# The chain of index operations of a gathered graph layer: three pieces to a substep instead of two, ending at substep 6 instead of 10

## The chip, the cores and the metric

The kernel runs on one core of one Trainium2 chip. The metric is the device time of one execution in microseconds. The engines are TensorE (PE, with its weight loads as PEld), VectorE (DVE), ScalarE (ACT), GpSimd (POOL) and SyncE (SP); each works through its own instructions in order, and they wait for each other by semaphores.

## The reference, cut to what matters

Two graph layers run over 8 batches of 2048 nodes with 256 channels, on one adjacency matrix. The first layer takes, for each node, the first 25 neighbours by index, gathers their normalised rows, and takes the maximum; the second is an attention over all neighbours with 4 heads.

```
scores = jnp.where(A != 0, -jnp.arange(N), -inf)
vals, idx = jax.lax.top_k(scores, 25)
feats = X[idx]                      # 25 rows of 256 per node
agg = feats.max(axis=2)
x = x + relu(concat([X, agg]) @ W + b)
...
attention = softmax(where(adj == 0, NEG, leaky_relu(e_src + e_dst)))
x = x + layernorm(relu(attention @ h + bias) + h)
```

## The kernel before, in words

The nodes are cut into 128 tiles of 128 rows (16 to a batch), and the attention into 128 units: one head of four tiles of rows, against all 16 column tiles. Everything runs in one software pipeline that is written out by hand. Each engine has the same double loop, over steps `j` and, in each, 16 substeps `s`, and at each place issues whatever is due there. So the order of the work on an engine is the order of this loop, and a due piece that isn't ready holds up all that stands behind it on that engine.

In step `j`, with `i = j + 1`, the work on these tiles and units meets:

- Tile `i`: SP has loaded its adjacency, ACT makes its mask (L1014), PE transposes it (L880), and at substep 13 PE packs the neighbours into 256 groups of eight bits, `kps` (L900).
- Tile `i - 1`: DVE finds its first 25 neighbours. This is the chain of index operations, `first_neighbours` (L534 to L577), in 21 pieces numbered 0 to 20. Pieces 0 and 1 make a key for each group; 2 to 8 are four rounds of MAX8 (L551), which finds the eight largest, with a MATCH_REPLACE8 (L549), which removes them, between rounds; 9 to 12 turn the groups found into 200 candidates; 13 to 19 are four rounds of the same (L573, L570) on the candidates; 20 writes the index `idx` (L576) and releases POOL by `idx_ok`. Each piece waits until the one before it has completed (`top.ready()`). There are two buffers of `idx`.
- The same tile, on POOL (L513 to L525): after `idx_ok` it issues 25 indirect DMAs of 128 rows of 1 KB from the table in HBM into `gath`, in three groups of 8, 8 and 9. A group waits until DVE has reduced the tile before it in the same group's buffer (`red_ok`).
- Tile `i - 2`: DVE reduces each group of gathered rows to their maximum, in two halves (`take_max`, L579 to L586, TENSOR_REDUCE): group 0 at substeps 4 and 5, group 1 at 9 and 10, group 2 at 14 and 15. The first half of a group waits until all its gathers have landed.
- Tile `i - 3`: PE multiplies by the layer's weights, DVE adds the residual at substep 7 (`residual_norm`, L601) and takes statistics (up to L615), ACT normalises, PE projects, SP stores x1 (L391, after L601).
- Unit `j - 20`: for each substep ACT makes `rb` (L1092, up to four ahead of DVE), DVE takes its minimum with the mask into `gt` (`unit_edges`, L706, the first thing in a substep, up to seven ahead of PE), and PE multiplies (L946). The units behind it are finished in `unit_rows` (L716 to L773) at substeps 0, 1 and 4 to 7.

Two stretches differ. In the first 14 steps there are no units; there DVE, ACT and SP also build the table of normalised rows for all batches, in quarters: SP loads `x0` (L458), DVE takes statistics two substeps later (L625, at substeps 2 and 10), and its result four substeps on (L638) lets ACT make the rows, which SP stores before it loads the next quarter. And once in a batch, for 16 substeps, DVE and ACT make the batch's attention values (`values`, L688, L692, L695); those steps are called the batch boundary below.

DVE's loop calls the pieces of one substep in this order: the table's quarters, `unit_edges`, the first part of the chain, a piece of `unit_rows`, late pieces of the unit before, `residual_norm`, the second part of the chain, a piece of `unit_rows`, `take_max`, the factors and values. Which pieces are due where stands in small tables (L776 to L780); `TOP` is the chain's.

Of the kernel before, what the change touches and what calls it, by code (L numbers as in the profile page):

```python
# [84 lines left out]
def free(eng, sem, n):  # L85

    if n > 0:
        eng.wait_ge(sem, n)


def over(ap, axis, shape):

    return ap.unsqueeze(axis).to_broadcast(shape)


def graph_layers(nc, x, adj, w0, b0, w1, a_src, a_dst, bias1, gamma1, beta1, c_ident, c_bits, c_base, c_bit, c_ofs, out):
    with ExitStack() as ctx:
# [184 lines left out]
        def tile_at(k):  # L282

            return k if 0 <= k < NB else None

        def unit_at(u):

            return u if 0 <= u < UNITS else None
# [11 lines left out]
        def table_quarter(j, s, offset):  # L300

            g = j * NT + s - offset
            if g < 0:
                c, rest = divmod(g + NT, NT // NQ)
            else:
                c, rest = divmod(g, NT // 2)
                c += NQ
            return c if rest == 0 and 0 <= c < B * NQ else None
# [36 lines left out]
        def whole_run(block):  # L345
# [182 lines left out]
            def _(dve):  # L528
# [5 lines left out]
                def first_neighbours(k, piece):  # L534
                    top.ready()
                    if piece == 0:

                        dve.wait_ge(keys_ok, k + 1)
                        top.done(v.scalar_tensor_tensor(key[:], kps[:, 0:NG], 0.0, base[:], ALU.is_gt, ALU.mult))
                    elif piece == 1:  # L540

                        v.tensor_tensor(key[:], key[:], kps[:, 0:NG], ALU.add).then_inc(bytes_ok, 1)
                        dve.wait_ge(bytes_ok, k + 1)
                    elif piece < 9:

                        r, replace = divmod(piece - 2, 2)
                        eight = k32[:, 8 * r:8 * r + 8]
                        if replace:
                            top.done(v.match_replace(out=key[:], in_to_replace=eight, in_values=key[:], imm_value=0.0))  # L549
                        else:  # L550
                            top.done(v.max(eight, key[:]))  # L551
                    elif piece == 9:
                        top.done(v.tensor_copy(ki[:], k32[:, 0:S]))
                    elif piece == 10:

                        v.tensor_scalar(b8[:], ki[:], 8, 3, ALU.logical_shift_right, ALU.logical_shift_left)
                        top.done(v.tensor_tensor(an[:], over(ki[:], 2, [P, S, GB]), over(bitc[:], 1, [P, S, GB]),
                                                 ALU.bitwise_and))
                    elif piece == 11:
                        top.done(v.tensor_tensor(cand[:].rearrange("p (s g) -> p s g", s=S), over(b8[:], 2, [P, S, GB]),  # L560
                                                 over(ofsc[:], 1, [P, S, GB]), ALU.subtract))
                    elif piece == 12:

                        top.done(v.scalar_tensor_tensor(cand[:], an[:].rearrange("p s g -> p (s g)"), 0.0,
                                                        cand[:], ALU.is_gt, ALU.mult))
                    elif piece < 20:
                        r, replace = divmod(piece - 13, 2)
                        eight = c32[:, 8 * r:8 * r + 8]
                        if replace:
                            top.done(v.match_replace(out=cand[:], in_to_replace=eight, in_values=cand[:], imm_value=0.0))  # L570
                        else:
                            free(dve, idx_ok, k)
                            top.done(v.max(eight, cand[:]))  # L573
                    else:

                        v.tensor_scalar(idx[k % 2][:], c32[:, 0:S], -1.0, float(k // NT * ROWS + N), ALU.mult, ALU.add)\  # L576
                         .then_inc(idx_ok, 1)  # L577
# [40 lines left out]
                def norm_quarter(c, piece):  # L618

                    r = rs0[c % 2]  # L620
                    quarter.ready()
                    if piece == 0:
                        dve.wait_ge(x0_in[c % 2], (c // 2 + 1) * 16)
                        for t in range(Q):
                            ins = v.bn_stats(st0[:, t, :], x0[c % 2][:, t, :])  # L625
                        quarter.done(ins)
                    elif piece == 1:
                        free(dve, x0_norm, c)
                        for t in range(Q):
                            ins = v.bn_aggr(mv0[:, t, :], st0[:, t, :])  # L630
                        quarter.done(ins)
                    elif piece == 2:
                        v.tensor_copy(r[:], mv0[:, :, 1]).then_inc(x0_var, 1)
                    elif piece == 3:
                        dve.wait_ge(x0_root, c + 1)
                        quarter.done(v.reciprocal(r[:], r[:]))
                    else:
                        v.scalar_tensor_tensor(nm0[c % 2][:], mv0[:, :, 0], -1.0, r[:], ALU.mult, ALU.mult)\  # L638
                         .then_inc(x0_norm, 1)
# [133 lines left out]
                        v.tensor_tensor(o, f1[:], o, ALU.add).then_inc(unit_done, 1)  # L773


                TOP = {s: (2 * s, 2 * s + 1) for s in range(0, 10)} | {10: (20, None)}  # L776
                ROWS_AT = {4: (0, 1), 5: (2, 3), 6: (4, 5), 7: (6, 7), 12: (8, None)}
                LATE = {0: 10, 1: 11, 4: 12, 5: 13, 6: 14}
                NORM = {7: (0,), 8: (1,), 9: (2,), 11: (3,), 12: (4,)}
# [15 lines left out]
                def attention_weights():  # L795

                    dve.wait_ge(weight_in, 16 * 9)
                    for k in range(2):
                        w = r1[:, k, 0:C].rearrange("p (h e) -> p h e", h=H)
                        for j, a in enumerate((asrc, adst)):  # L800
                            link(v.tensor_tensor(wa_tmp, w, a, ALU.mult))
                            link(v.tensor_reduce(r1[:, k, C + H * j:C + H * j + H], wa_tmp, AX_X, ALU.add))
                    dve.sem_inc(r1_ok, 1)
# [15 lines left out]
                for j in STEPS:  # L819
                    i = j + 1  # L820
                    for s in range(NT):
                        for piece in range(5):
                            c = table_quarter(j, s, 2 + piece)
                            if c is not None:
                                norm_quarter(c, piece)
                        if j == 1 and s == 8:
                            attention_weights()
                        ta, tb = TOP.get(s, (None, None))
                        ra, rb_ = ROWS_AT.get(s, (None, None))
                        u0, u1, u2 = (unit_at(j - EDGES - d) for d in range(3))  # L830
                        if u0 is not None:
                            unit_edges(u0 * NT + s)
                        if tile_at(i - 1) is not None and ta is not None:
                            first_neighbours(i - 1, ta)
                        if u1 is not None and ra is not None:
                            unit_rows(u1, ra)
                        if u2 is not None and s in LATE:
                            unit_rows(u2, LATE[s])
                        for piece in NORM.get(s, ()):
                            if tile_at(i - 3) is not None:  # L840
                                residual_norm(i - 3, piece)
                        if tile_at(i - 1) is not None and tb is not None:
                            first_neighbours(i - 1, tb)
                        if u1 is not None and rb_ is not None:
                            unit_rows(u1, rb_)
                        if tile_at(i - 2) is not None and s in MAXES:
                            take_max(i - 2, *MAXES[s])
                        if tile_at(i - 2) is not None and s in (11, 15):
                            whole_max(i - 2, s // 15)
                        b = batch_at(j, FACTORS)  # L850
                        if b is not None and s in (3, 6, 8, 9):
                            factors(b, (3, 6, 8, 9).index(s))
                        for piece, offset in ((2, 2), (1, 1), (0, -1)):
                            if value_at(j, s, offset) is not None:
                                values(value_at(j, s, offset), piece)
                    if i % NT == 0 and NT <= i <= NB:
                        whole_checks(i // NT - 1)
# [515 lines left out]
```

## Time and profile before

| | us |
|---|---|
| median of 3 runs (lowest to highest) | 4906.81 (4904.48 to 4912.36) |
| profiled execution | 4906.79 |
| its span, first to last instruction | 4904.0 |
| DVE busy in the span | 4126.5 (84%) |
| PE busy | 3446.7 (70%) |
| POOL busy | 3150.8 (64%) |
| ACT busy | 2943.3 (60%) |

An engine's busy time is the time in which its instructions ran; waits and the issue of DMAs by SP are not in it. In the rows below L706 is line 706 of the kernel, `a<-b,c` names what an instruction writes and reads without buffer numbers, and times on the left of a timeline are microseconds from the start of the span. An idle time stands with what ended it behind an arrow; "issue" is idle time that no recorded wait explains.

### The profile page before, as it was taken

What the parts mean: (1) busy time and instruction counts of PE and PEld (TensorE: products, weight loads), DVE (VectorE), ACT (ScalarE), POOL (GpSimd) and SP (SyncE); (2) the same over time, 40 slices, a digit from 0 to 9 for tenths busy, and PEclk for the clock granted to TensorE, in tenths of its full rate; (3) what the DMA queues carried; (4) which work ended last, traced back from release to release, by engine and by line L of the source; (5) the groups of instructions that cost most, each with busy time, mean ns of one, the idle gap of its engine ahead of it and who ended that gap; (6) DMA issues with size and microseconds to landing.
All of it is one profiled execution on the core that took longest, in us unless ns stands there. A gap on an engine that the chain in (4) does not pass through costs nothing. (4 is left out here: it accounts for less than half of the span.)

```text
span 4904.0 us, 142828 instructions
## 1 busy us (share of the span) xinstructions
PE 3446.7 (70%) x56348; PEld 3059.3 (62%) x56348; DVE 4126.5 (84%) x9990; ACT 2943.3 (60%) x7050; POOL 3150.8 (64%) x3204
## 2 busy tenths in 40 slices
PE   1232338777677867777688777777687877787898
PEld 0121227766677756776577666767577766677798
DVE  4666679888988999888988899888988899887666
ACT  3333236666666666666666666666666666665776
POOL 3666776777677776777677766777677766775000
PEclk9555559998899989999799988999799998999899
DMA  6777777777677776777677776777677776776221
GB/s 190 206 214 209 192 196 184 208 200 196 173 202 200 194 198 185 199 198 204 166 197 201 198 192 180 207 204 196 175 196 201 202 197 182 203 195 145 62 80 29
DMA packets 427907, 901.35 MB, mean 184 GB/s; under 512 B 77401, under 2 KB 242914, under 8 KB 427234
## 3 DMA queue, kind: packets, MB, share of 16 engines
q0 software_dynamic: 153600, 419.64, 38.5%
q1 hardware_dynamic: 273634, 472.57, 29.8%
q8 instruction: 444, 7.27, 0.6%
q14 instruction: 229, 1.88, 0.1%
HBM read 757.15 MB, written 134.75 MB: 182 GB/s over the span
## 5 line engine op out<-in xcount | busy, mean ns | idle before, releaser
L522 POOL DMA_INDIRECT gath<-table,idx x3200 | 3150.6, 985 | 1355.6 <-issue 939.3
L1092 ACT ACTIVATE rb<-srcb,kd 128x512 bf16<-128x512 f32 x2048 | 1438.4, 717 | 1116.4 <-DVE gt L706 1107.2
L585 DVE TENSOR_REDUCE part<-gath 128x128 f32<-128x1024 f32 (+1 forms) x768 | 1527.3, 1991 | 428.9 <-DMA gath<-table,idx 421.9
L946 PE MATMUL acc<-val,gt 128*128 128x130 bf16 x24576 | 1748.1, 231 | 100.9 <-DVE gt L706 88.2
L946 PEld LDWEIGHTS acc<-val,gt 128*128 128x128 bf16 x24576 | 1591.6, 103 | 197.3 <-DVE gt L706 116.7
L706 DVE TENSOR_TENSOR gt<-rb,maskq 128x512 bf16<-128x512 bf16 x2048 | 842.7, 419 | 102.4 <-ACT rb L1092 48.5
L962 PE MATMUL macc<-val,maskq 128*128 128x65 bf16 x24576 | 854.0, 195 | 29.5 <-issue 27.9
L962 PEld LDWEIGHTS macc<-val,maskq 128*128 128x128 bf16 x24576 | 817.3, 99 | 34.1 <-issue 33.6
L880 PE MATMUL tps<-identb,mask_h 128*128 128x128 bf16 x2048 | 183.9, 242 | 428.2 <-ACT mask_h L1014 427.7
L880 PEld LDWEIGHTS tps<-identb,mask_h 128*128 128x128 bf16 x2048 | 138.4, 108 | 470.2 <-ACT mask_h L1014 455.7
L890 PE MATMUL kps<-w_sb,hT 128*128 128x256 f32 x1024 | 310.8, 456 | 2.0 <-ACT hT L1006 1.5
L1024 ACT ACTIVATE mT<-tps,minus 128x1024 bf16<-128x1024 bf16 x256 | 281.0, 1098 | 34.7 <-PE tps L880 34.5
L918 PE MATMUL cps<-r,h1T 128*128 128x264 f32 x512 | 196.4, 518 | 144.6 <-ACT h1T L1038 144.0
L1014 ACT ACTIVATE mask_h<-adj_h,minus 128x1024 bf16<-128x1024 int32 x256 | 290.4, 1134 | 0.0
L910 PE MATMUL cps<-ident,h 128*128 128x128 f32 x256 | 62.9, 332 | 315.7 <-ACT h L1034 314.9
L1078 ACT CAST val<-flat 128x520 bf16<-128x520 f32 x256 | 156.9, 618 | 204.9 <-DVE flat L692 162.6
L869 PE MATMUL cps<-ident,hx 128*128 128x128 f32 x256 | 66.1, 348 | 301.0 <-DVE agg L594 276.9
L890 PEld LDWEIGHTS kps<-w_sb,hT 128*128 128x128 f32 x1024 | 222.4, 228 | 38.5 <-ACT hT L1006 2.5
L869 PEld LDWEIGHTS cps<-ident,hx 128*128 128x128 f32 x256 | 30.0, 164 | 322.9 <-DVE agg L594 297.9
L910 PEld LDWEIGHTS cps<-ident,h 128*128 128x128 f32 x256 | 28.1, 154 | 325.5 <-ACT h L1034 325.5
L918 PEld LDWEIGHTS cps<-r,h1T 128*128 128x128 f32 x512 | 112.1, 243 | 187.9 <-ACT h1T L1038 172.5
L551 DVE MAX8 k<-key 128x8 f32<-128x256 f32 x512 | 214.6, 419 | 1.2
(132 smaller groups left out, 3864.7 us busy)
## 6 DMA issues: line engine op xcount, KB each, us to landing
adj_h<-adj SPq DMA_DIRECT2D x256, 512.0 KB
maskT_d<-mT SPq DMA_DIRECT2D x128, 512.0 KB
maskq<-maskT_d SPq DMA_DIRECT2D x128, 512.0 KB
gath<-table,idx POOLq DMA_INDIRECT x3200
srcb<-src_d SPq DMA_DIRECT2D x128, 256.0 KB
hp_d<-hps SPq DMA_DIRECT2D x128, 130.0 KB
hpl<-hp_d SPq DMA_DIRECT2D x128, 130.0 KB
hq<-hp_d SPq DMA_DIRECT2D x32, 520.0 KB
```

The costliest lines, as they stand in the source:

```text
L522: pool.indirect_dma_start(out=gath[g][:, i, :], out_offset=None, in_=table[0:(b + 1) * ROWS], in_offset=bass.IndirectOffsetOnAxis(ap=idx[k ...
L551: top.done(v.max(eight, key[:]))
L585: v.tensor_reduce(part[:, g, c], gath[g][:, :, c].rearrange("p s c -> p c s"), AX_X, ALU.max)\
L706: v.tensor_tensor(gt[n % D][:].rearrange("p (t r) -> p t r", t=Q), rb[n % DR][:].rearrange("p (t r) -> p t r", t=Q), maskq[q % 2][:, :, jt ...
L880: ins = turn(tps[:, i * P:(i + 1) * P], mask_h[hf][:, i * P:(i + 1) * P], identb[:])
L890: mm(o, hT[:, i, :], w0_sb[:, i, :], start=(i == 0), stop=False)
L918: mm(cps[:, 0:W1N], h1T[:, i, :], r1[:, i, :], start=(i == 0), stop=(i == 1))
L946: ins = mm(o, gt[n % D][:, t * P:(t + 1) * P], val[:, jt * H + h, part, :], start=(jt == 0 and part == 0 and t % 2 == 0), stop=(jt == NT - ...
L962: ins = mm(macc[:, t * w:(t + 1) * w], maskq[q % 2][:, t, jt, :], val[:, jt * H + h, part, E + 1:V], start=(t == 0 and jt == 0 and part == ...
L1014: a.activation(mask_h[hf][:], adj_h[hf][:], ACT.Square, bias=minus1[:, 0:1], scale=4.0, accum_out=chk[k // NT % 2][:, 0, m % (2 * NT):m % ...
L1024: a.activation(mT[k % 2][:, hf * (NT // 2):(hf + 1) * (NT // 2), :].rearrange("p t r -> p (t r)"), tps[:], ACT.Sign, bias=minus1[:, 0:1], ...
L1092: a.activation(rb[n % DR][:], srcb[h % 2][:], ACT.Relu, bias=kd[b % 2][:, jt, h:h + 1], scale=BIG).then_inc(relu_ok, 1)
```

## The change

The table of the chain gets three pieces to a substep, for substeps 0 to 6, instead of two for substeps 0 to 9 and one at 10. Two of the three are called where the first was called (right after `unit_edges`, one behind the other), and the third where the second was. Nothing else is changed: the pieces, their order and their waits are the same.

```diff
-                TOP = {s: (2 * s, 2 * s + 1) for s in range(0, 10)} | {10: (20, None)}
+                TOP = {s: ((3 * s, 3 * s + 1), (3 * s + 2,)) for s in range(0, 7)}
...
-                        ta, tb = TOP.get(s, (None, None))
+                        ta, tb = TOP.get(s, ((), ()))
...
-                        if tile_at(i - 1) is not None and ta is not None:
-                            first_neighbours(i - 1, ta)
+                        if tile_at(i - 1) is not None:
+                            for piece in ta:
+                                first_neighbours(i - 1, piece)
...
-                        if tile_at(i - 1) is not None and tb is not None:
-                            first_neighbours(i - 1, tb)
+                        if tile_at(i - 1) is not None:
+                            for piece in tb:
+                                first_neighbours(i - 1, piece)
```

## Rows read from the trace of the kernel before

**Rows 1.** The page, busy time of each engine (share of the span), instructions.

```profile
PE 3446.7 (70%) x56348; PEld 3059.3 (62%) x56348; DVE 4126.5 (84%) x9990; ACT 2943.3 (60%) x7050; POOL 3150.8 (64%) x3204
```

**Rows 2.** Waits of the whole run: total us, times, longest.

```profile
DVE part L585 <- DMA gath<-table,idx: 421.9, 94, 12.3
POOL gath L522 <- DVE idx L576: 404.7, 99, 64.4
```

**Rows 3.** Busy us by stretch: PE, PEld, DVE, ACT, POOL; clock, DMA share, GB/s.

```profile
65.20:501.20 436.00, 125.16 (x648) 81.83 (x648) 297.34 (x761) 136.78 (x298) 290.36 (x307) 0.61 0.75 208
525.10:681.30 156.20, 55.66 (x283) 36.69 (x283) 108.85 (x239) 40.69 (x85) 118.39 (x125) 0.57 0.73 191
2484.40:2815.80 331.40, 266.32 (x4413) 236.44 (x4413) 292.92 (x709) 214.25 (x530) 244.76 (x252) 0.92 0.74 195
2879.40:2998.30 118.90, 73.58 (x938) 65.69 (x939) 116.00 (x269) 78.01 (x179) 72.85 (x68) 0.73 0.63 160
```

**Rows 4.** Groups on POOL, ordinary stretch 2484.4 to 2815.8: busy, mean ns, idle before.

```profile
L522 POOL DMA_INDIRECT gath<-table,idx x252 | 245.3, 974 | 86.8 <-issue 73.4 <-DVE idx L576 12.2 <-DVE part L585 1.2
```

**Rows 5.** Groups on DVE, the same stretch (ten steps).

```profile
L585 DVE TENSOR_REDUCE part<-gath 128x128 f32<-128x1024 f32 (+1 forms) x60 | 120.0, 2000 | 35.8 <-DMA gath<-table,idx 35.4 <-issue 0.4
```

**Rows 6.** DVE's timeline, one ordinary step: start, us, instruction, idle before.

```profile
2508.54 2.15 DVE L585 TENSOR_REDUCE part<-gath 128x128 f32<-128x1152 f32 x1
...
2527.50 0.42 DVE L706 TENSOR_TENSOR gt<-rb,maskq 128x512 bf16<-128x512 bf16 x1
2527.83 0.09 DVE L570 MATCH_VALUE_LOAD cand<-c,cand 128x8 f32 x1
...
2528.17 0.42 DVE L742 TENSOR_TENSOR f<-f,bias_b 128x256 f32<-128x256 f32 x1
...
2528.84 0.36 DVE L573 MAX8 c<-cand 128x8 f32<-128x200 f32 x1
2529.12 0.41 DVE L745 SCALAR_TENSOR_TENSOR f<-f,hq 128x256 f32<-128x256 f32 x1
...
2534.09 0.37 DVE L576 TENSOR_SCALAR idx<-c 128x25 uint32<-128x25 f32 x1
...
2537.19 0.74 DVE L706 TENSOR_TENSOR gt<-rb,maskq 128x512 bf16<-128x512 bf16 x2
2543.75 2.11 DVE L585 TENSOR_REDUCE part<-gath 128x128 f32<-128x1152 f32 x1 [5.81 <-DMA gath<-table,idx]
```

**Rows 7.** POOL's timeline: last gathers of two tiles, first after a boundary.

```profile
2536.01 0.95 POOL L522 DMA_INDIRECT gath<-table,idx  x1 [0.30 <-issue]
...
2868.07 1.46 POOL L522 DMA_INDIRECT gath<-table,idx  x1 [0.30 <-issue]
...
2998.55 0.94 POOL L522 DMA_INDIRECT gath<-table,idx  x1 [16.83 <-DVE idx L576]
```

**Rows 8.** DVE's timeline at a batch boundary and one step after it.

```profile
2879.39 2.08 DVE L585 TENSOR_REDUCE part<-gath 128x128 f32<-128x1152 f32 x1 [9.96 <-DMA gath<-table,idx]
...
2998.11 0.17 DVE L576 TENSOR_SCALAR idx<-c 128x25 uint32<-128x25 f32 x1
...
3030.59 0.17 DVE L576 TENSOR_SCALAR idx<-c 128x25 uint32<-128x25 f32 x1
```

**Rows 9.** Groups on DVE, table stretch 65.2 to 501.2 (12 steps).

```profile
L585 DVE TENSOR_REDUCE part<-gath 128x128 f32<-128x1024 f32 (+1 forms) x72 | 139.2, 1948 | 46.5 <-DMA gath<-table,idx 43.1 <-issue 3.3
L625 DVE BATCH_NORM_STATS2 st<-x 128x6 f32<-128x256 f32 x96 | 33.8, 413 | 81.8 <-DMA x<-x 81.7
```

**Rows 10.** DVE's timeline, table stretch: a piece and the next of the chain.

```profile
267.42 0.36 DVE L573 MAX8 c<-cand 128x8 f32<-128x200 f32 x1
267.82 0.09 DVE L570 MATCH_VALUE_LOAD cand<-c,cand 128x8 f32 x1
```

**Rows 11.** SP's timeline, DMA issues of the ordinary step of rows 6.

```profile
2528.95 0.34 SPq L391 DMA_DIRECT2D x_d<-hx  x1
...
2533.00 0.32 SPq L387 DMA_DIRECT2D maskT_d<-mT  x1
```

## Prediction

> **What bounds the kernel now.** The profiled execution took 4906.79 us (span 4904.0 and 2.8 around it), the median of the runs shown (4906.81), so a saving in the span comes off 4906.8. The page's busy shares come first: DVE 84%, PE 70%, POOL 64% [rows 1]. No engine looks full, but the POOL share misleads: its gathers are issued with a gap that is not counted as busy. In the ordinary stretch 252 gathers took 974 ns each, and 241 gaps of 73.4 us together (0.30 each) lie between them [rows 4]. A tile's 25 gathers so take 25 x (0.974 + 0.305) = 31.9 us of POOL at least.
>
> The second view is the list of waits: over the run DVE waited 421.9 us for gathers to land, and POOL 404.7 us for DVE's index [rows 2]. Two engines that wait for each other are bound by a loop, not by either. The third is the table by stretch [rows 3]: the table stretch (12 tiles, POOL and DVE both with room), the fill (125 gathers in 156.2 us, 1.25 each: POOL without a pause), the ordinary steps (331.4 us for 252 gathers, so 32.9 us per tile against POOL's 31.9) and the batch boundary, where DVE is busy for 116.0 of 118.9 us and POOL then idles 16.8 us for one index [rows 7].
>
> The fourth, DVE's timeline, shows the loop in an ordinary step [rows 6]. Third-group maxima begin at 2508.54; the next index is written at 2534.09, 25.6 us later. POOL ends its last gather at 2536.01 + 0.95 = 2536.96 [rows 7], and DVE, ready at 2537.93 (2537.19 + 0.74), gets the landing at 2543.75: 6.8 us after POOL's end, a wait of 5.81. So landing, 25.6 us of DVE, 31.9 us of POOL and 6.8 us of landing make two steps: 64.3 / 2 = 32.1. Where the landing is late (POOL ends at 2868.07 + 1.46, DVE is let go at 2879.39: 9.9 us [rows 7, 8]) they make 67.4 / 2 = 33.7. The mean of 32.9 lies between.
>
> **The change, part by part.** *Fewer DVE instructions or more?* The same 21 pieces, in the same order, with the same instructions; the gathers, too, are the same 25 a tile. Work: 0.
>
> *More exposed dependences.* A piece waits for the one before it. In the ordinary step a MAX8 lets an independent instruction start 0.28 us after it (2528.84 to 2529.12 [rows 6]); in the table stretch, where the next piece follows at once, that is 0.40 (267.42 to 267.82 [rows 10]). A pair back to back costs 0.12. Before, with units running, two pairs stand so (4-5 and 6-7); after, nine: one in each of substeps 0, 1, 4, 5, 6, two in 2 and 3. Seven more are 0.84 us of DVE a step. The ordinary step without its wait for gathers is (331.4 - 35.8) / 10 = 29.6 us [rows 3, 5]; it becomes 30.4, still under POOL's 31.9. POOL covers it there; at the boundary nothing does. [...]
>
> *The index comes earlier.* From the edge of substep 7 to the index DVE needs 2534.09 - 2527.50 = 6.6 us [rows 6]. Seven pieces leave that part for substeps 0 to 6: three match-replaces (0.34: 2527.83 to 2528.17), three MAX8 (0.28) and the index's 0.08, 2.0 together [rows 6]. From landing to index: 25.6 - 6.6 + 2.0 + 0.84 = 21.8. The loop becomes (31.9 + 6.8 + 21.8) / 2 = 30.3, and with the late landing of 9.9 it is 31.8: both under 31.9. **POOL's own rate is the next bound.** From index to the third maxima DVE now has 2537.93 - 2527.50 - 2.0 = 8.4 us of work; POOL ends 6.8 before the landing, so the index is there first. The gather buffers don't hold POOL either: group 1 starts 8 gathers (10 us) after group 0, while its maxima end some 7 us after the index; group 2 starts 20 us on, 14 after the landing, and its maxima take under 5.
>
> *What is queued behind.* In substeps 0 to 6 an edge stands behind one more piece, and everything of substep 7 comes 2.8 us later. PE (266.3 of 331.4 us [rows 3]) and ACT (214.3) have the room; DVE's remaining wait of 1.5 us a step covers the rest. L612 still stands two long reductions after the variance it waits for. SP's store of x1 waits for substep 7's L601; behind it lie an adjacency load, the mask store and two activation loads (the store of x1 goes at 2528.95, the mask's at 2533.00 [rows 11]). They feed the next steps, so lateness costs nothing by itself, but they now start nearer to the landing: a rival, below.
>
> *Sum.* Ordinary steps: POOL idles 12.2 + 1.2 us in eleven waits, 3.3 of them the usual gap [rows 4]; 10.1 in ten tiles, 1.0 a tile. Per batch 13 tiles are paced so (from the restart in the boundary's last step to the next batch's first tile), in six batches 78, and 12 in the last: 90 us. At each restart the index after it comes 3030.59 - 2998.11 = 32.5 us later now [rows 8]; with 0.84 it is 1.5 behind POOL, which seven times costs 10. Boundary: landing at 2879.39 to the restarting index at 2998.11 is 118.7 us [rows 8]; minus 6.6, plus 2.0, plus three times 0.84 it is 116.6, so 2.1 less, seven times: 15. Fill: POOL runs without a pause already: 0. Table stretch: DVE waits 46.5 us for gathers and 81.8 for x0 in 12 steps [rows 9]. The former (3.9 a step) should go; against it, six more pieces (six times 0.40) stand before the substep that releases ACT's rows and so the next x0 load: 2.4; and x0 waits that the gather waits hid may grow, by nothing or by as much again. Net -1.5 to +0.9 a step, -18 to +11 in all; I take 4 gained. Together 90 - 10 + 15 + 4 = 99: **4808 us.**
>
> **Rivals.** *Gathers slow down (slower).* Place: POOL's instruction itself. Gathers took 974 ns beside ordinary DVE work, but 72.85 / 68 = 1071 ns beside the boundary's [rows 3]. If denser DVE work does that everywhere, a tile takes 25 x (1.071 + 0.305) = 34.4 us, 1.5 more than now: 90 x 1.5 = 135, less the 9 of the other terms: 5033. The point: above 1010 ns the ordinary steps get longer. Against it: in the fill gathers run without a pause at 947. The Trainium skill, "SBUF — State Buffer", section "A bandwidth-pool intuition that's wrong", speaks for this rival: it says that GpSimd can be kept from writing descriptors while DVE holds a shared port.
>
> *Landings come later (a partial gain, or none).* If SP's transfers now fall on the last gathers, the landing grows. At 10.1 us the loop and POOL are equal; at 12.1 the loop is 32.9 and the ordinary steps win nothing: 4898; halfway, 4853. The latest landing shown is 9.9 [rows 7, 8].
>
> *Nothing moves.* If DVE's step itself grew by 3.3 us (0.47 a pair instead of 0.12), the wait would only become work: 4905.
>
> **Chances.** POOL-paced as forecast 0.72 (4775 to 4850: with the better end of the table stretch and pairs at nothing, or a third of the ordinary gain lost); later landings 0.15, most of it between 4840 and 4890; nothing moves 0.06; slower gathers 0.07. The range 4775 to 4875 holds nearly all of the first and half of the second. About 0.2%, 10 us, is what a measurement of this kernel tells from no change: faster by more 0.83, same 0.09, slower 0.08.
>
> **What would show it.** Right: POOL's idle <- DVE idx in an ordinary stretch falls from 12.2 to under 3, gathers stay near 975 ns, a tile takes 31.9, and DVE still waits 1 to 2 us a step for gathers. In substeps 0 to 6 the second of two adjacent pieces starts some 0.12 us later than an independent instruction would. Wrong: gathers over 1010 ns; landings 10 us or more after POOL's end; DVE's wait gone while the step is still 33 us; or long DVE waits for acc or rb, which I cost at nothing.

## The result: 4792.0 us, 2.3% faster than before

The changed kernel takes 4792.01 us (median of 4 runs, 4791.45 to 4794.95) against 4906.03 for the kernel before on the same chip (4 runs, 4904.48 to 4912.36). The ratio is 0.9766, with an interval of 0.975 to 0.9783. That is 114 us less, where 99 were forecast; 4792 lies 16 us under the forecast (4808) and inside the range (4775 to 4875).

The page of the kernel after first, its span and the busy times of its engines, as in [rows 1].

```profile
span 4790.3 us, 142823 instructions
...
PE 3389.5 (71%) x56348; PEld 3013.6 (63%) x56348; DVE 4191.4 (87%) x9990; ACT 2942.3 (61%) x7050; POOL 3158.3 (66%) x3204
```

The instruction counts are those of before. DVE is busy for 64.9 us *longer* in a span that is 113.7 us *shorter*: the change costs DVE time and takes away waits. Which ones, the list of waits of the kernel after says (total us, times, longest), the same view as [rows 2].

```profile
PE acc L948 <- DVE gt L706: 224.6, 232, 3.8
...
POOL gath L522 <- DVE idx L576: 198.4, 32, 57.3
DVE part L585 <- DMA gath<-table,idx: 183.9, 63, 12.0
...
POOL gath L522 <- DVE part L585: 92.9, 77, 6.4
```

Both halves of the loop have about halved: POOL waited 404.7 us in 99 places for an index and now waits 198.4 in 32, and DVE's wait for gathers fell from 421.9 us to 183.9. The two other lines show what grew. PE waits for DVE's `gt` more than before (224.6 us, 88.2 before), and POOL waits more for a gather buffer (the last line; 11.6 us before). Whether these cost anything is read by stretch. The table of stretches of the kernel after (columns as in [rows 3]): table stretch, fill, ten ordinary steps, batch boundary.

```profile
67.10:487.90 420.80, 122.35 (x648) 79.35 (x648) 302.18 (x760) 136.70 (x297) 293.08 (x306) 0.60 0.81 217
503.90:661.30 157.40, 58.39 (x306) 38.33 (x307) 114.13 (x239) 42.97 (x91) 118.94 (x126) 0.58 0.72 194
2419.80:2741.50 321.70, 251.77 (x4440) 224.85 (x4437) 298.05 (x709) 214.64 (x533) 245.40 (x251) 0.98 0.76 201
1162.10:1282.30 120.20, 73.27 (x897) 63.47 (x893) 112.35 (x259) 75.97 (x175) 73.61 (x72) 0.80 0.66 168
```

The ordinary stretch takes 321.7 us for 251 gathers, 32.0 us for 25 of them or 1.28 each, where [rows 3] had 32.9. The fill still issues one gather in 1.25 us, so there POOL had nothing to gain in rate. The groups of that ordinary stretch of the kernel after, gathers and maxima, answer to [rows 4, 5]:

```profile
L522 POOL DMA_INDIRECT gath<-table,idx x251 | 246.3, 981 | 76.5 <-issue 74.9 <-DVE part L585 1.5
...
L585 DVE TENSOR_REDUCE part<-gath 128x128 f32<-128x1024 f32 (+1 forms) x60 | 119.9, 1998 | 18.4 <-DMA gath<-table,idx 18.0 <-issue 0.3
```

POOL's 12.2 us of waiting for the index are gone; no such releaser is listed any more. What is left, 74.9 us over the 251 gathers, is the fixed gap of 0.30 us. So POOL works without a pause, and DVE still waits 1.8 us a step for it: POOL paces. The same can be seen in one ordinary step of the kernel after, on DVE's timeline (columns as in [rows 6]).

```profile
1356.70 2.15 DVE L585 TENSOR_REDUCE part<-gath 128x128 f32<-128x1152 f32 x1
...
1364.18 0.43 DVE L551 MAX8 k<-key 128x8 f32<-128x256 f32 x1
1364.53 0.14 DVE L758 TENSOR_TENSOR nm<-negm,var 128x4 f32<-128x4 f32 x1
...
1365.38 0.42 DVE L551 MAX8 k<-key 128x8 f32<-128x256 f32 x1
1365.84 0.09 DVE L549 MATCH_VALUE_LOAD key<-k,key 128x8 f32 x1
...
1368.34 0.36 DVE L564 SCALAR_TENSOR_TENSOR cand<-an,cand 128x200 f32<-128x200 int32 x1
1368.73 0.37 DVE L573 MAX8 c<-cand 128x8 f32<-128x200 f32 x1
1369.02 0.41 DVE L725 TENSOR_TENSOR graw<-acc,ratio 128x260 f32<-128x260 f32 x1
1369.47 0.42 DVE L767 TENSOR_TENSOR f<-f,gamma_b 128x256 f32<-128x256 f32 x1
...
1377.92 0.17 DVE L576 TENSOR_SCALAR idx<-c 128x25 uint32<-128x25 f32 x1
...
1386.15 0.75 DVE L706 TENSOR_TENSOR gt<-rb,maskq 128x512 bf16<-128x512 bf16 x2
1388.53 2.15 DVE L585 TENSOR_REDUCE part<-gath 128x128 f32<-128x1152 f32 x1 [1.63 <-DMA gath<-table,idx]
```

From the third maxima to the index it is 1377.92 - 1356.70 = 21.2 us (25.6 before; 21.8 forecast), and from the index until DVE is ready for the next third maxima 1386.15 + 0.75 - 1377.92 = 9.0 (8.4 forecast). On POOL's timeline of the same step, the last gather of one tile and the first of the next:

```profile
1380.47 1.22 POOL L522 DMA_INDIRECT gath<-table,idx  x1 [0.30 <-issue]
1381.99 0.95 POOL L522 DMA_INDIRECT gath<-table,idx  x1 [0.30 <-issue]
```

The index stood ready 4.1 us before POOL asked for it (1377.92 and 1381.99), and the new tile begins after the ordinary gap. The gathers that POOL ended at 1381.69 had landed by 1388.53, 6.8 us later, as in the step of [rows 6, 7].

### The profile page after: what moved, and what is told of

The parts are those of the page before. It is cut to its first block and busy times, and to the rows that moved or that the text cites. A ratio compares the mean times of both kernels' runs of the same rounds, so it can differ in the third digit from the quotient of the medians.

```text
span 4790.3 us, 142823 instructions
## 1 busy us (share of the span) xinstructions
PE 3389.5 (71%) x56348; PEld 3013.6 (63%) x56348; DVE 4191.4 (87%) x9990; ACT 2942.3 (61%) x7050; POOL 3158.3 (66%) x3204
## 5 line engine op out<-in xcount | busy, mean ns | idle before, releaser
L948 PE MATMUL acc<-val,gt 128*128 128x130 bf16 x24576 | 1703.2, 226 | 261.5 <-DVE gt L706 224.6
L948 PEld LDWEIGHTS acc<-val,gt 128*128 128x128 bf16 x24576 | 1528.7, 101 | 374.0 <-DVE gt L706 267.7
L585 DVE TENSOR_REDUCE part<-gath 128x128 f32<-128x1024 f32 (+1 forms) x768 | 1525.5, 1989 | 192.2 <-DMA gath<-table,idx 183.9
L964 PE MATMUL macc<-val,maskq 128*128 128x65 bf16 x24576 | 892.3, 198 | 40.4 <-issue 38.1
L964 PEld LDWEIGHTS macc<-val,maskq 128*128 128x128 bf16 x24576 | 855.2, 101 | 45.4 <-issue 45.2
L920 PE MATMUL cps<-r,h1T 128*128 128x264 f32 x512 | 171.0, 462 | 102.9 <-ACT h1T L1040 101.1
L573 DVE MAX8 c<-cand 128x8 f32<-128x200 f32 x512 | 186.2, 364 | 9.5
L920 PEld LDWEIGHTS cps<-r,h1T 128*128 128x128 f32 x512 | 99.0, 215 | 137.9 <-ACT h1T L1040 124.0
L1105 ACT ACTIVATE f<-f,negm 128x64 f32<-128x64 f32 x512 | 170.3, 336 | 8.1 <-DVE negm L752 8.1
L1113 ACT ACTIVATE f<-f,nm,var 128x64 f32<-128x64 f32 x448 | 160.3, 428 | 17.1 <-DVE nm L758 15.3
```

The lines of the kernel that those rows point to most:

```text
L585: v.tensor_reduce(part[:, g, c], gath[g][:, :, c].rearrange("p s c -> p c s"), AX_X, ALU.max)\
L920: mm(cps[:, 0:W1N], h1T[:, i, :], r1[:, i, :], start=(i == 0), stop=(i == 1))
L948: ins = mm(o, gt[n % D][:, t * P:(t + 1) * P], val[:, jt * H + h, part, :], start=(jt == 0 and part == 0 and t % 2 == 0), stop=(jt == NT - ...
L964: ins = mm(macc[:, t * w:(t + 1) * w], maskq[q % 2][:, t, jt, :], val[:, jt * H + h, part, E + 1:V], start=(t == 0 and jt == 0 and part == ...
```

## The experiments

Theory, from the prediction: the loop of DVE and POOL set the pace; the change takes it under POOL's own 31.9 us; beyond that nothing but cheap pairs matters. Rivals: DVE's own work paces, before or after; it is the spreading of the pieces and not the place of the index; pairs cost nothing, or much.

**Where the gain arises.** In the first kernel only the table stretch has the new order; in the second all but the table stretch.

```diff
+                OLD = {s: ((2 * s,), (2 * s + 1,)) for s in range(0, 10)} | {10: ((20,), ())}
...
-                        ta, tb = TOP.get(s, ((), ()))
+                        ta, tb = (TOP if j < 14 else OLD).get(s, ((), ()))
```

(The second has `OLD if j < 14 else TOP`.)

> The new table of the chain holds in steps before 14 alone, the old one after. Theory (the index leaves before substep 10's wait for x0, so POOL's unbroken fill begins earlier): the index of tile 20 came 26.6 us earlier after the change (738.2 against 764.8 us), nearly all of it from steps before 14, so about 20 to 26 us of the 114 us gain: 4880 to 4886 us. Rival (packing three to a substep saves the same in every step with a chain): 14 of 128 steps, 12 us: 4894 us.

> The old table of the chain holds in steps before 14, the new one after: the other part alone. Theory: the ordinary steps become POOL's (31.9 us per tile instead of 32.9) and the boundaries win a little, 114 less 20 to 26: 4812 to 4818 us, and the two parts add up to the whole. Rival (same in every step): 4804 us. Rival (each part needs the other, because a late fill keeps POOL behind): the two gains together fall short of 114 us by over 20.

The kernel before took 4925.48 us on the chip of these two, so only the ratios compare with the forecasts. The first took 4910.86 us, 0.9973 of before [0.996, 0.9986], some 13 us less; the second 4817.9, 0.9783 [0.9767, 0.9799], some 107 less. Together 120 against 114 for the whole: the parts add up, within the intervals. Both sizes miss the theory, which had 20 to 26 for the first and 88 to 94 for the second, and by its size the first result is the rival's. By its place it isn't: with the new order the index of tile 13 is written at 514.8 us, with the old one, in the second kernel on the same chip, at 532.8, so the first kernel was 18 us ahead there, while the rival's even saving in every step would have needed gains in the boundary steps that the stages of the kernel after don't have (below). By tile 20 its lead is 13 (755.9 against 769.1), but from step 14 on it is the second kernel that has the new order. What the early part is worth by itself is so 13 us by this run; no run shows where the rest of the 18 went.

**Who paces, before and after.** The last gather of each tile is left out in both kernels; POOL's tile gets 1.28 us shorter and DVE's work stays.

```diff
-                        for i, s in enumerate(GROUPS[g]):
+                        for i, s in enumerate(GROUPS[g][0:8]):
...
-                        for s in GROUPS[g]:
+                        for s in GROUPS[g][0:8]:
...
+                    v.memset(gath[2][:, 8, :], 0.0)
```

> The kernel after, with the 25th gather of each tile left out (its rows are zeros written once; DVE's work is the same). Theory (after the change POOL's own rate paces the ordinary steps): a tile takes POOL 24 x 1.285 = 30.8 us instead of 32.1, so some 90 ordinary tiles save 1.0 to 1.3 us each, until DVE's own 30.1 us holds: 4675 to 4705 us. Rival (DVE or the landing paces it now): less than 25 us saved, over 4767 us. Rival (still a loop of two steps): half of 1.28 us, 58 us saved, 4734 us.

> The kernel before, with the 25th gather of each tile left out in the same way. Theory (before the change a loop of landing, DVE, POOL over two steps paced the kernel): a saving of 1.28 us in POOL gives half, 0.64 us in each of some 100 steps of the table stretch and the ordinary stretches, and 1.28 in six steps of the fill: about 70 us, 4825 to 4850 us. Rival (POOL alone paced it before, too): 1.28 us in the same steps, about 135 us: 4772 us. Rival (DVE alone paced it): under 20 us: over 4886 us.

On the kernel after it gave 4671.98 us (0.9492 of before [0.9476, 0.9507]; the kernel after itself 0.9766), on the kernel before 4815.51 (0.9785 [0.9769, 0.9802]). By the ratios that is some 134 us saved and some 105; both are more than the theory's 87 to 117 and 56 to 81, and by stage some 30 us of either lie outside the ordinary steps. What is read here is the ordinary step alone. The maxima's group in ten ordinary steps of the kernel after with 24 gathers:

```profile
L585 DVE TENSOR_REDUCE part<-gath 128x128 f32<-128x1024 f32 (+1 forms) x60 | 119.9, 1998 | 3.6 <-DMA gath<-table,idx 3.1 <-issue 0.3
```

and the two groups of the kernel before with 24, over ten ordinary steps:

```profile
L522 POOL DMA_INDIRECT gath<-table,idx x243 | 237.4, 977 | 84.5 <-issue 70.4 <-DVE idx L576 12.9 <-DVE part L585 1.2
...
L585 DVE TENSOR_REDUCE part<-gath 128x128 f32<-128x1024 f32 (+1 forms) x60 | 120.0, 2001 | 24.5 <-DMA gath<-table,idx 24.0 <-issue 0.4
```

Averaged over the 75 ordinary steps (first piece of one tile to that of the next), the step of the kernel after falls from 31.94 to 30.73 us: 1.21 of POOL's 1.28, as it must where POOL paces. DVE's wait falls from 18.4 to 3.6 us in ten steps, so it is about used up: some 30 us is DVE's own step. The step of the kernel before falls from 32.92 to 32.08, 0.84 us. A pure loop gives half of what POOL saves (0.64), POOL alone all. It lies between, although POOL's wait for the index stays (12.9 against 12.2): the loop binds in some steps, POOL's rate in others. POOL's timeline of the kernel before bears that out: in 26 of the 75 ordinary steps POOL's tile begins after a gap under 0.6 us, so all but without a wait, and in the other 49 after a longer one.

**Index early, or pieces early?** All pieces but the last go as in the change; the last, which writes the index, stays at substep 10.

```diff
-                TOP = {s: ((3 * s, 3 * s + 1), (3 * s + 2,)) for s in range(0, 7)}
+                TOP = {s: ((3 * s, 3 * s + 1), (3 * s + 2,)) for s in range(0, 6)} | {6: ((18, 19), ()), 10: ((20,), ())}
```

> Three pieces to a substep as after the change, but the last one, which writes the index and lets POOL go, stays at substep 10. Theory (where the index stands is the whole gain): from landing to index DVE again has 25.6 + 0.8 us, POOL's waits for the index come back (over 1 us a step), ordinary steps take 32.9 to 33.3 us, and the table stretch loses 1 to 2 us a step: ratio 0.999 to 1.010. Rival (packing the chain into early substeps helps by itself, since substeps 7 to 10 become free for edges, rows and PE): ratio near 0.98.

It took 4966.9 us, 1.0112 of before [1.0095, 1.0129]: 55 us slower than before, a little more than forecast. By stage the ordinary steps are 19 us longer than in the kernel before (33.17 us a step), the 19 boundary steps 37 (785 against 748) and the table stretch 13. The two groups over ten of its ordinary steps:

```profile
L522 POOL DMA_INDIRECT gath<-table,idx x253 | 246.2, 973 | 90.1 <-issue 73.2 <-DVE idx L576 15.4 <-DVE part L585 1.5
...
L585 DVE TENSOR_REDUCE part<-gath 128x128 f32<-128x1024 f32 (+1 forms) x60 | 119.3, 1989 | 31.5 <-DMA gath<-table,idx 31.1 <-issue 0.3
```

POOL's wait for the index is back, and larger than before (15.4). One instruction's place decides the sign; the crowded pieces alone only cost.

**Earlier still, later, and closer.** Four to a substep with the index at 5; three, then two, with the index at 8; and the three of the change back to back.

```diff
+                TOP = {s: ((4 * s, 4 * s + 1), (4 * s + 2, 4 * s + 3)) for s in range(0, 5)} | {5: ((20,), ())}
...
+                TOP = {s: ((3 * s, 3 * s + 1), (3 * s + 2,)) for s in range(0, 3)} | {s: ((2 * s + 3,), (2 * s + 4,)) for s in range(3, 9)}
...
+                TOP = {s: ((3 * s, 3 * s + 1, 3 * s + 2), ()) for s in range(0, 7)}
```

> Four pieces to a substep, the index at substep 5, one substep earlier than after the change. Theory (the ordinary steps are POOL's now, and the index is 4 us early already): ordinary steps stay at 31.9 us; twelve adjacent pairs instead of nine add 0.36 us to DVE, which waits 1.9 us a step and covers it; only the restarts after a boundary win about 1 us each. Ratio to the kernel before 0.973 to 0.979, against 0.9766 for three pieces. Rival (each substep by which the index moves pays the same, 114 us / 4 = 28 us): 0.971 or less.

> Three pieces in substeps 0 to 2, two in 3 to 8: the index at substep 8, half way between the two kernels. Theory (a loop of two steps, bound by POOL from below): from landing to index DVE has 23.3 us instead of 25.6 or 21.8, the loop is (31.9 + 7.4 + 23.3) / 2 = 31.3, under POOL's 31.9 at the mean landing and 0.6 over it at the late ones, so about three quarters of the gain come: ratio 0.980 to 0.986. Rival (the same for each substep): half the gain, 0.988. Rival (only the three-to-a-substep packing matters): under a third, 0.993.

> Three to a substep as after the change, but all three back to back: fourteen adjacent pairs instead of nine, the index at the same place. Theory (a pair costs 0.12 us; POOL covers DVE in ordinary steps, nothing does at the boundaries): 0.6 us more DVE a step, DVE's wait for gathers falls from 1.9 to about 1.3 us, the ordinary step stays at 31.9, and three boundary steps in each of seven batches cost 0.6: 13 us, ratio 0.979. Rival (DVE paces the steps): 0.6 us in 128 steps, 77 us, ratio 0.992. Rival (a pair costs nothing): 0.9766, and DVE's step without its wait stays at 30.0 us.

| variant | time, us | ratio to before | ordinary step | DVE's idle time before maxima in it | 19 boundary steps |
|---|---|---|---|---|---|
| before | 4906.03 | 1 | 32.92 | 3.40 | 748 |
| change, index at 6 | 4792.01 | 0.9766 [0.975, 0.9783] | 31.94 | 1.64 | 749 |
| four, index at 5 | 4811.23 | 0.9807 [0.9791, 0.9823] | 31.93 | 1.01 | 755 |
| three then two, index at 8 | 4810.71 | 0.9802 [0.9785, 0.9818] | 32.11 | 2.51 | 748 |
| three back to back | 4825.31 | 0.9829 [0.9812, 0.9845] | 32.06 | 0.94 | 758 |

(Steps and idle times are means over the 75 ordinary steps of each profiled run; the three variants share a chip whose kernel before took 4908.94.) The index at 5 doesn't shorten the ordinary step at all, as POOL's pace demands, and with its extra pairs the boundary steps are 6 us longer and the table stretch 4 (425 against 421): worse than forecast, and the rival in which every substep pays falls. The index at 8 comes out as forecast. Back to back costs more than the theory said (0.9829, not 0.979): DVE's own ordinary step, without the wait for gathers, grows by 0.83 us, from 30.30 to 31.13. That is still under POOL's pace in the mean, and the 75 ordinary steps take only 9 us longer together, but the boundary and the steps behind it pay in full (758 against 749, 532 against 523). So pairs aren't free, and POOL hides them only in part.

**Pairs apart.** If adjacency costs and the index must stay early, the pieces of substeps 4 to 6 can be kept apart by the row pieces that DVE has there anyway.

```diff
-                TOP = {s: ((3 * s, 3 * s + 1), (3 * s + 2,)) for s in range(0, 7)}
+                TOP = {s: ((3 * s, 3 * s + 1), (), (3 * s + 2,)) for s in range(0, 4)}\
+                    | {s: ((3 * s,), (3 * s + 1,), (3 * s + 2,)) for s in range(4, 7)}
...
+                        ta, tm, tb = TOP.get(s, ((), (), ()))
...
                         if u1 is not None and ra is not None:
                             unit_rows(u1, ra)
+                        if tile_at(i - 1) is not None:
+                            for piece in tm:
+                                first_neighbours(i - 1, piece)
                         if u2 is not None and s in LATE:
```

The kernel after ran again beside it, on the same chip.

> As after the change, index at substep 6, but in substeps 4 to 6 the three pieces stand apart, with a row piece or a late piece between: six adjacent pairs instead of nine. Theory (a pair costs DVE 0.12 to 0.18 us; POOL covers it in ordinary steps, nothing does at the boundaries): ordinary steps stay at 31.9 us, DVE's wait for gathers grows from 1.9 by 0.4 to 0.5 us, and the three boundary steps of each of seven batches win 8 to 11 us: 0.16 to 0.23% under the kernel after, measured beside it. Rival (pairs cost nothing): no difference, and DVE's wait stays at 1.9 us.

> The kernel after, unchanged, on the same chip as the version with the pieces apart. Ratio to the kernel before 0.975 to 0.978, as measured; ordinary steps 31.9 us, table stretch about 1 us a step shorter than before.

It took 4769.38 us (5 runs, 4766.05 to 4777.77), 0.9741 of before [0.9725, 0.9756]; the kernel after there took 4792.87 (4788.31 to 4794.6), 0.9787 [0.9774, 0.9801]. So it beats both kernels; the runs don't overlap. Against the kernel after it is 23.5 us by the medians, over twice the 8 to 11 that were forecast, and 11.7 in the two profiled spans (4784.6 and 4772.9), which are the fastest run of the one and nearly the slowest of the other. (The ratio of the kernel after, a little over what was expected, overlaps with its first interval.) DVE's timeline of this kernel, in the step of the same tile as above:

```profile
1362.75 0.36 DVE L564 SCALAR_TENSOR_TENSOR cand<-an,cand 128x200 f32<-128x200 int32 x1
1363.03 0.42 DVE L725 TENSOR_TENSOR graw<-acc,ratio 128x260 f32<-128x260 f32 x1
1363.37 0.36 DVE L573 MAX8 c<-cand 128x8 f32<-128x200 f32 x1
1363.65 0.40 DVE L767 TENSOR_TENSOR f<-f,gamma_b 128x256 f32<-128x256 f32 x1
...
1371.61 0.17 DVE L576 TENSOR_SCALAR idx<-c 128x25 uint32<-128x25 f32 x1
```

The instructions are the same; L564, L573, L725 and L767 now stand so that none directly follows the one whose completion it waits for. For L767 that is not an instruction it reads from: L725 belongs to another unit, but all row pieces wait for the row piece before them (`rows.ready()`, as `top.ready()` in the chain). From L564 to the index it is 8.86 us here and 1377.92 - 1368.34 = 9.58 in the kernel after: 0.72 us less, for three pairs of the chain and three of row pieces, 0.12 each. Whether the row pieces could do without their wait, no run tries. The groups over ten ordinary steps of this kernel:

```profile
L522 POOL DMA_INDIRECT gath<-table,idx x250 | 243.8, 975 | 76.2 <-issue 75.0 <-DVE part L585 1.2
...
L585 DVE TENSOR_REDUCE part<-gath 128x128 f32<-128x1024 f32 (+1 forms) x60 | 119.9, 1999 | 24.2 <-DMA gath<-table,idx 23.8 <-issue 0.3
```

DVE's saving goes into its wait (24.2 us, and 18.9 in the kernel after beside it), since POOL paces there; the ordinary step gains 0.05 us (31.84 against 31.89 on this chip). The boundary steps (744 against 750 in all) and the steps after them (520 against 526) gain most of what the profiled runs show.

## Why the prediction was right, and what it mis-sized

*The bound and its successor.* Right. POOL's wait for the index in ten ordinary steps went from 12.2 us to none, the tile takes 32.0 us against the forecast 31.9 (the product there, 25 x 1.279, is 31.98), and leaving out a gather now saves nearly all of POOL's time. That the place of the index does it, and not that of the pieces, is shown by the kernel that holds it back.

*The stages.* Cut at the first piece of each tile, the profiled runs give 12 steps of the table stretch 436 to 421 us, six of the fill 192 to 183, 19 boundary steps 748 to 749, the 14 after them 541 to 523, and 75 ordinary ones 2469 to 2395: 115 less in all. The last three lose 91, where the sum said 90 - 10 + 15 = 95. That is close, though not term by term. The restart was costed at 1.5 us behind POOL; here are DVE's index and the next at a boundary of the kernel after, as in [rows 8],

```profile
1282.11 0.17 DVE L576 TENSOR_SCALAR idx<-c 128x25 uint32<-128x25 f32 x1
...
1317.65 0.17 DVE L576 TENSOR_SCALAR idx<-c 128x25 uint32<-128x25 f32 x1
```

and POOL's first gather behind the boundary:

```profile
1282.55 0.99 POOL L522 DMA_INDIRECT gath<-table,idx  x1 [16.25 <-DVE idx L576]
```

The next index comes 35.5 us later, not 32.5, so POOL waits 2.4 to 3.7 us at six of the seven restarts (1.1 at the first), and the step to the next index is here 2.2 us longer than the forecast's 33.3. From the landing before this boundary to its index it was 115.4 us (118.7 in [rows 8]), better than the 116.6 forecast. If all seven were like this one, that would be some 15 us lost and 8 won, two errors that cancel in part; that the three terms together come within 4 us is so in part luck.

*The term that failed.* "Table stretch ... Net -1.5 to +0.9 a step, -18 to +11 in all; I take 4 gained", with "Fill: POOL runs without a pause already: 0". Measured: 15 and 9, so 24 for the 4 forecast, more than the whole error of 15. (The kernel with the new order in these steps alone was 13 us faster at its end.) In the table stretch the groups of the kernel after say how, against [rows 9]:

```profile
L522 POOL DMA_INDIRECT gath<-table,idx x306 | 293.7, 960 | 128.0 <-issue 84.4 <-DVE part L585 38.7 <-DVE idx L576 4.9
...
L585 DVE TENSOR_REDUCE part<-gath 128x128 f32<-128x1024 f32 (+1 forms) x72 | 139.5, 1951 | 5.8 <-issue 5.3 <-DVE r L802 0.5
...
L625 DVE BATCH_NORM_STATS2 st<-x 128x6 f32<-128x256 f32 x96 | 33.7, 414 | 100.3 <-DMA x<-x 100.3
```

DVE's idle time before the maxima fell from 46.5 to 5.8 us (3.4 a step less), that before L625 grew from 81.8 to 100.3 (1.5 a step, not the 2.4 or more that was allowed for), and DVE's busy time grew by 4.8 us ([rows 3] and the table of stretches above) and its other idle time by 2.2 (0.6 a step together; four more pairs stand adjacent there, not seven, since without units most of them were adjacent before): net 1.3 a step, the 15. That was the good end of the bounds, and the prediction took a value near the middle. The fill's own rate did stay (1.25 us a gather). But the order in a step matters for when it starts: before, the x0 wait of L625 stood ahead of the index in substep 10, and now it stands behind it. The index of tile 13 comes 21.1 us earlier (524.8 to 503.7): the tile's first piece starts 13.2 earlier (501.2 to 487.9), and the other 7.9 are the index's earlier place in its own step. That the fill's 9 us come from this earlier start is argued; no run isolates it.

*Pairs.* Right in kind and in size: DVE's ordinary step without the wait went from 29.52 to 30.30 us, 0.78 for seven pairs, 0.11 each where 0.12 was forecast. (The five more of the kernel with all three back to back cost 0.17 each.) On the timeline of the kernel after, L549 starts 0.46 us behind the MAX8 that it follows directly (1365.38 to 1365.84), and L758, which doesn't need the MAX8, 0.35 behind one (1364.18 to 1364.53). The Trainium skill, "VectorE: DVE Perf Modes", section "The DRAIN you can't avoid", reports for eight copies in a row that a semaphore after each costs nothing extra. Here a wait between neighbours costs 0.11 to 0.12 us, by these rows and by the kernel with the pieces apart.

*A sentence that was wrong.* "The gather buffers don't hold POOL either": in the table stretch POOL waits 38.7 us for the maxima to free one, as the group above shows, and 92.9 in the whole run. In the ordinary steps it is 1.5 us in ten. Whether it costs anything in the table stretch no run tests.

*The rivals.* Slower gathers: 981 ns against 974, far from the 1010 that would decide. The Trainium skill ("SBUF — State Buffer", section "A bandwidth-pool intuition that's wrong") has GpSimd blocked until VectorE lets go of the shared port; in the ordinary steps no row shows a gather held for long, the longest of 1864 taking 1.73 us (1.70 before); in the boundary steps a few take up to 2.72 us (2.80 before). Later landings: the time from POOL's last gather to DVE's release averages 7.4 us over the 58 tiles from tile 20 on where DVE waits, 8.0 over 79 before, so none. That nothing moves, with 0.47 us a pair: 0.11 measured. The waits costed at nothing grew (PE's for DVE at L948, L946 in the kernel before, from 88.2 to 224.6 us) and cost nothing in the ordinary steps, which stand at POOL's pace.

## What to carry to other kernels

Where two engines wait for each other and neither is full, find the one instruction that releases the other's queue and move it ahead of the work that doesn't need it; moving the work around it without it gains nothing. Once the wait is gone from the trace of that queue, stop: earlier still pays nothing, and crowding is paid wherever the crowded engine is the bound. Keep an instruction apart from the one whose completion it waits for, by work that both can do without.

## What the runs showed of the hardware

- POOL leaves 0.30 us between two gathers that nothing shows (74.9 us over 251), which is not counted as busy: an engine at 76% busy in the ordinary stretch (245.40 of 321.70 us) is full.
- Six adjacent pairs on DVE in which the second waits for the first, spread without any other edit, are worth 0.72 us of a step and 11.7 to 23.5 us of the run. That is more than was expected; by stage most of it lies at the boundary, where DVE has few waits to hide them, and behind it.
- The kernel before took from 4901 to 4925 us (medians) on the chips of these runs, 0.5% apart; so times from different chips are compared here by their ratios to it, and the stages of different runs only to a few us (the kernel after had 749 us in its boundary steps on one chip and 750 on another).
